# Convolution after attention: image loads on ScalarE's queue, part of the normalisation on GpSimd, all additions on VectorE

### What is the reference?

```python
x = x + _L0_conv_ref(_gn(x), ...)       # attention layer
z = _gn(x)                              # (v - mean) / sqrt(var + eps), 32 groups of 3 channels
conv = lax.conv_general_dilated(z, rhs, window_strides=(1, 1), padding='SAME',
           dimension_numbers=('NHWC', 'HWIO', 'NHWC'), feature_group_count=96)   # 5x5 depthwise
x = x + ((conv * alpha[0, 0] + bias[0, 0]) * z + z)
```

### Which lines change?

The loads of the row constants and of the 4 row groups of image n + 1 are issued by ScalarE, at groups 5, 9, 13 and 17 of image n, each behind a wait for the stores of that row group of image n - 1. The sync engine only stores. ScalarE makes z for the first three channels of a group and GpSimd for the fourth; VectorE makes all additions, the one of a group behind the gate of the next. TensorE waits for both parts of z.

```diff
 (sync engine)
-                with sp.Fori(0, NI // 2 - 1) as k:
+                with sp.Fori(0, NI // 2) as k:
                     for u in range(2):
-                        n = 2 * k + u
-                        finish(n, u)
-                        load_rows(n + 2, u)
-                        for r in range(PR):
-                            sp.wait_ge(out_stored[r], 16 * NWB * (n + 1))
-                            load(n + 2, u, r)
-                for u in range(2):
-                    finish(NI - 2 + u, u)
+                        finish(2 * k + u, u)
 (ScalarE)
+                NEXT_AT = {5: 0, 9: 1, 13: 2, 17: 3}
+                def step(n, u, k, ahead):
+                    act.wait_ge(y_in[u], 16 * (1 + PR) * (k + 1))
                     for g in range(NCG):
+                        if ahead and g in NEXT_AT:
+                            r = NEXT_AT[g]
+                            act.wait_ge(out_stored[r], 16 * NWB * n)
+                            if r == 0:
+                                load_rows(nc.scalar, n + 1, 1 - u)
+                            load_image(nc.scalar, n + 1, 1 - u, r)
                         act.wait_ge(gated, BANKS + NCG * n + g - 2)
-                        for i in range(CG):
+                        for i in range(ZA):          # ZA = 3
 ...
 (TensorE)
                             pe.wait_ge(z_ready, NCG * n + g + 1)
+                            pe.wait_ge(z_ready_pool, NCG * n + g + 1)
 ...
 (VectorE, behind the gate of group g)
-                            if g - 1 in DVE_ADDS:
-                                dve.wait_ge(gated, BANKS + NCG * n + g)
-                                add_group(nc.vector, u, g - 1, added_dve)
+                            if g:
+                                add_group(n, u, g - 1)
+                        add_group(n, u, NCG - 1)
 (GpSimd)
-                        for g in POOL_ADDS:
-                            pool.wait_ge(gated, BANKS + NCG * n + g + 1)
-                            add_group(nc.gpsimd, u, g, added_pool)
+                        pool.wait_ge(y_in[u], 16 * (1 + PR) * (k + 1))
+                        img = y_img[u][:, :].rearrange("p (b c) -> p c b", c=C)
+                        for g in range(NCG):
+                            pool.wait_ge(gated, BANKS + NCG * n + g - 2)
+                            pool.sem_inc(z_turn, 1)
+                            for i in range(ZA, CG):
+                                c = CG * g + i
+                                zz = nc.gpsimd.tensor_scalar(z[g % 3][:, i, :], img[:, c, :], rows[u][:, 1, c:c + 1],
+                                                             rows[u][:, 2, c:c + 1], ALU.mult, ALU.add)
+                            zz.then_inc(z_ready_pool, 1)
```

More of the change, by code:

```diff
@@ L120, in attention_then_conv @@
         rows_mm, rows_evac, rows_stored = sem("rows_mm"), sem("rows_evac"), sem("rows_stored")
+        z_turn = sem("z_turn")
         band_in, band_copied = [sem("band_in0"), sem("band_in1")], [sem("band_copied0"), sem("band_copied1")]
         y_in = [sem("y_in0"), sem("y_in1")]
-        z_ready, conv_done, gated, added_dve, added_pool, out_stored = (
-            sem("z_ready"), sem("conv_done"), sem("gated"), sem("added_dve"), sem("added_pool"),
+        z_ready, z_ready_pool, conv_done, gated, added_dve, out_stored = (
+            sem("z_ready"), sem("z_ready_pool"), sem("conv_done"), sem("gated"), sem("added_dve"),
             [sem(f"out_stored{r}") for r in range(PR)])
@@ L984, in attention_then_conv @@
             v = [phase_c.enter_context(nc.sbuf_tensor(f"gated_z{u}", [128, CG, BLK], F32)) for u in range(3)]
-            POOL_ADDS = [g for g in range(NCG) if g % 3]
-            DVE_ADDS = [g for g in range(NCG) if g % 3 == 0]
+            ZA = 3
             HALVES = ((slice(64, 128), 0), (slice(0, 64), NWB))
@@ L997, in conv_bank, with load_rows, load_image @@
                 return (bk(3), bk(4), bk(5), bk(6))[g % BANKS]
+            def load_rows(queue, n, u):
+                queue.dma_start(rows[u][:, :, :].rearrange("p s c -> p (s c)"),
+                                rows_dram[bass.ds(n + 1, 1), :, :].rearrange("a p c -> (a p) c")).then_inc(y_in[u], 16)
+            def load_image(queue, n, u, r):
+                queue.dma_start(y_img[u][PC * r:PC * r + PC, :],
+                                y_patch[bass.ds(n + 1, 1), r, :, :, :, :].rearrange("a w b v c -> (a w) (b v c)")
+                                ).then_inc(y_in[u], 16)
             block = phase_c.enter_context(nc.Block())
@@ L1009, in _ @@
                                  ).then_inc(band_in[i % 2], 16)
[L1011 to L1019, removed]
                 def store(n, u, r):
@@ L1034, in _ @@
                     sp.wait_ge(band_copied[u], 2)
-                    load_rows(u, u)
+                    load_rows(sp, u, u)
                     for r in range(PR):
-                        load(u, u, r)
+                        load_image(sp, u, u, r)
                 def finish(n, u):
-                    sp.wait_ge(added_dve, 1 + len(DVE_ADDS) * (n + 1))
-                    sp.wait_ge(added_pool, 2 + len(POOL_ADDS) * (n + 1))
+                    sp.wait_ge(added_dve, 3 + NCG * (n + 1))
                     for r in range(PR):
                         store(n, u, r)
-                with sp.Fori(0, NI // 2 - 1) as k:
+                with sp.Fori(0, NI // 2) as k:
                     for u in range(2):
-                        n = 2 * k + u
-                        finish(n, u)
-                        load_rows(n + 2, u)
-                        for r in range(PR):
-                            sp.wait_ge(out_stored[r], 16 * NWB * (n + 1))
-                            load(n + 2, u, r)
-                for u in range(2):
-                    finish(NI - 2 + u, u)
+                        finish(2 * k + u, u)
                 for r in range(PR):
@@ L1064, in _ @@
                                          ACT.Copy, scale=alpha_col).then_inc(band_copied[0], 1)
-                def step(n, u):
-                    act.wait_ge(y_in[u], 16 * (1 + PR) * (k_of(n, u) + 1))
+                NEXT_AT = {5: 0, 9: 1, 13: 2, 17: 3}
+                def step(n, u, k, ahead):
+                    act.wait_ge(y_in[u], 16 * (1 + PR) * (k + 1))
                     img = y_img[u][:, :].rearrange("p (b c) -> p c b", c=C)
                     for g in range(NCG):
+                        if ahead and g in NEXT_AT:
[4 more added lines that the diff above has]
+                            load_image(nc.scalar, n + 1, 1 - u, r)
                         act.wait_ge(gated, BANKS + NCG * n + g - 2)
-                        for i in range(CG):
+                        for i in range(ZA):
                             c = CG * g + i
@@ L1076, in step @@
                         zz.then_inc(z_ready, 1)
[L1078 to L1082, removed]
+                step(0, 0, 0, False)
+                with act.Fori(0, NI // 2 - 1) as k:
+                    step(2 * k + 1, 1, k, True)
+                    step(2 * k + 2, 0, k + 1, True)
+                step(NI - 1, 1, NI // 2 - 1, False)
             @block.tensor
@@ L1101, in _, with add_group @@
                             mm.then_inc(conv_done, 1)
-            def add_group(engine, u, g, done):
+            def add_group(n, u, g):
+                nc.vector.wait_ge(gated, BANKS + NCG * n + g + 1)
                 part = y_img[u][:, :].rearrange("p (b c) -> p c b", c=C)[:, CG * g:CG * g + CG, :]
-                engine.tensor_tensor(part, v[g % 3][:, :, :], part, ALU.add).then_inc(done, 1)
+                nc.vector.tensor_tensor(part, v[g % 3][:, :, :], part, ALU.add).then_inc(added_dve, 1)
             @block.vector
@@ L1113, in _ @@
                                             alpha_col, None, ALU.mult).then_inc(band_copied[1], 1)
-                nc.vector.memset(v[0][:, :, :], 0.0).then_inc(added_dve, 1)
+                for q in range(3):
+                    nc.vector.memset(v[q][:, :, :], 0.0).then_inc(added_dve, 1)
                 for g in range(BANKS):
@@ L1121, in _ @@
                             dve.wait_ge(conv_done, NCG * n + g + 1)
[L1123 to L1126, removed]
+                            dve.wait_ge(added_dve, NCG * n + g + 1)
                             nc.vector.scalar_tensor_tensor(
@@ L1129, in _ @@
                                 gate_one[:, :], z[g % 3][:, :, :], ALU.add, ALU.mult).then_inc(gated, 1)
-                            if g - 1 in DVE_ADDS:
-                                dve.wait_ge(gated, BANKS + NCG * n + g)
-                                add_group(nc.vector, u, g - 1, added_dve)
+                            if g:
+                                add_group(n, u, g - 1)
+                        add_group(n, u, NCG - 1)
             @block.gpsimd
             def _(pool):
-                for q in (1, 2):
-                    nc.gpsimd.memset(v[q][:, :, :], 0.0).then_inc(added_pool, 1)
                 with pool.Fori(0, NI // 2) as k:
```

### Where does the old version spend its time?

How to read it: one execution, slowest core, us unless ns; L and a number is a source line. 1 busy time by engine, 2 the same in 40 slices (tenths; PEclk the granted TensorE clock), 3 DMA queues, 4 the chain that set the end, 5 groups by cost and what they waited for, 6 DMA issues and landing times. The chain is left out here.

```text
span 9480.6 us, 301322 instructions
## 1 busy us (share of the span) xinstructions
PE 8270.1 (87%) x102736; PEld 6953.9 (73%) x102736; DVE 6990.8 (74%) x14306; ACT 6257.1 (66%) x14899; POOL 2286.2 (24%) x2140
## 2 busy tenths in 40 slices
PE   7999999999999999999999999999999577777776
PEld 6777777777777777777777777777777466666665
DVE  7888888888888888888888888888888444444343
ACT  5666666666666666666666666666666477777776
POOL 1211111111111111111111111111121155544444
PEclk9999999999999999999999999999999789888888
DMA  3222222222222222222222222222222488888887
GB/s 120 72 67 70 67 69 68 69 66 67 69 67 68 67 68 69 68 69 68 66 70 68 67 68 68 69 70 67 69 72 56 126 179 178 180 179 176 174 180 160
DMA packets 1097165, 874.35 MB, mean 92 GB/s; under 512 B 958885, under 2 KB 981976, under 8 KB 1091844
## 3 DMA queue, kind: packets, MB, share of 16 engines
q1 hardware_dynamic: 1092868, 850.63, 37.1%
q0 software_dynamic: 3584, 13.69, 0.4%
HBM read 509.56 MB, written 355.49 MB: 91 GB/s over the span
## 5 line engine op out<-in xcount | busy, mean ns | idle before, releaser
L420 POOL TENSOR_TENSOR t_sb<-t_sb,mx 113x441 f32<-113x441 f32 (+1 forms) x1536 | 1275.8, 844 | 5690.4 <-DVE mx L664 5690.4
L1097 PE MATMUL bank<-z,band 128*64 128x112 f32 x24576 | 1415.9, 272 | 580.0 <-ACT z L1074 439.7
L1097 PEld LDWEIGHTS bank<-z,band 128*64 128x64 f32 x24576 | 1276.0, 144 | 719.9 <-ACT z L1074 566.1
L1074 ACT ACTIVATE z<-y_img,rows 128x116 f32<-128x116 f32 x3072 | 1482.0, 583 | 452.7 <-DMA y_img<-y_patch 396.6
L487 ACT ACTIVATE p<-t_sb 113x294 f32<-113x294 f32 (+1 forms) x1536 | 646.1, 421 | 1550.5 <-POOL t_sb L420 1537.9
L801 PE MATMUL ps_scores<-k_sb,q_sb 96*49 96x147 f32 x16384 | 1308.8, 301 | 116.7 <-issue 115.0
L1127 DVE SCALAR_TENSOR_TENSOR gated_z<-bank,small,z 128x464 f32<-128x464 f32 x768 | 538.1, 701 | 1145.5 <-PE bank L1097 1133.9
L1106 POOL TENSOR_TENSOR y_img<-gated_z,y_img 128x464 f32<-128x464 f32 x512 | 955.4, 1893 | 1024.1 <-DVE gated_z L1127 1023.9
L801 PEld LDWEIGHTS ps_scores<-k_sb,q_sb 96*49 96x49 f32 x16384 | 1029.6, 129 | 215.3 <-issue 210.5
L657 DVE TENSOR_TENSOR t_sb<-ps_scores,bias_sb 113x441 f32<-113x441 f32 (+1 forms) x1536 | 859.1, 559 | 195.3 <-PE ps_scores L801 184.8
L832 PEld LDWEIGHTS bank<-v,pt 113*49 113x49 f32 x16384 | 790.7, 126 | 205.7 <-issue 111.6
(11 more groups left out here) (92 smaller groups left out, 13685.0 us busy)
## 6 DMA issues: line engine op xcount, KB each, us to landing
y_img<-y_patch SPq DMA_DIRECT2D x128, 1392.0 KB, 21.8
out<-y_img SPq DMA_DIRECT2D x512, 294.0 KB
xres<-in_x SPq DMA_DIRECT2D x485, 252.0 KB
xin<-in_x SPq DMA_DIRECT2D x470, 252.0 KB
y_patch<-y_strip SPq DMA_DIRECT2D x1152, 70.9 KB
y_patch<-y_strip SPq DMA_DIRECT2D x384, 73.5 KB
y_patch<-y_strip SPq DMA_DIRECT2D x288, 60.8 KB
xres<-in_x SPq DMA_DIRECT2D x485, 34.1 KB
```

What stands on the lines that cost most here:

```text
L420: nc.gpsimd.tensor_tensor(t_sb[0:PAIRP, p0:p1], t_sb[0:PAIRP, p0:p1], mx[0:PAIRP, p0:p1].unsqueeze(3).broadcast_to([PAIRP, p1 - p0, NH, TOK]),
L1074: zz = nc.scalar.activation(z[g % 3][:, i, :], img[:, c, :], ACT.Identity, bias=rows[u][:, 2, c:c + 1], scale=rows[u][:, 1, c:c + 1])
L1097: mm = nc.tensor.matmul(conv_bank(g)[rows_, BLK * i + b0:BLK * i + b0 + OUTB], band[:, block, CG * g + i, rows_], z[g % 3][:, i, NWB * blo ...
```

### How long did it take before?

| what | value |
|---|---|
| median of 3 runs | 9482.13 us (9482.08 to 9495.17) |
| profiled execution, its own time | 9482.5 us |
| its span | 9480.6 us |
| busy in the span | PE 87%, PEld 73%, DVE 74%, ACT 66%, POOL 24% |
| convolution stage | the last 8 of 40 slices |
| POOL additions, line 1106 | 512, mean 1893 ns |
| z on ACT, line 1074 | 3072, mean 583 ns |
| image loads `y_img<-y_patch` | 128 of 1392.0 KB, median 21.8 us from issue to landing |
| stores `out<-y_img` | 512 of 294.0 KB |

### Did it help?

Slower: a run takes 2.0% more time than it did.

| kernel | median | ratio to before (95% interval) |
|---|---|---|
| before | 9482.1 us (4 runs, 9458.8 to 9495.17) | |
| with the change | 9669.85 us (4 runs, 9656.12 to 9677.52) | 1.0199 (1.0176 to 1.0222) |

The change made the kernel 2% slower, 188 us; the interval lies clear of 1. The profiled execution took 9677.5 us, its span 9675.7 us.

The account below looks back on a forecast made before the run. The prediction bounded the convolution stage by DMA work, 51 us an image, and TensorE, 49 us. With imperfect overlap it took 54.5 us, 6.2 less; over 32 images 198 us, so 9482 - 198 = 9284 us, range 9200 to 9410.

Parts of the forecast that it names:

- I take 54.5 us an image: Convolution stage: forecast time of an image, 6.2 us less than before, from floors of 51 us (DMA) and 49 us (TensorE).
- ScalarE waits in order for each quarter's stores: ScalarE's stream, convolution stage: a reason given why the floors won't overlap perfectly, within 54.5 us an image; no separate size.
- run beside the other stores: Convolution stage transfers: loads following each quarter's stores start some 20 us earlier for the first quarter, beside the remaining stores.
- The DMA floor: DMA engines, convolution stage: transfer work of 51 us an image that early loads cannot beat, since the bytes stay the same.
- The compute terms: Convolution stage, an image: ScalarE 34.7 us plus about 5 for issuing loads, VectorE 42.7, TensorE 44.3 plus 4.7 of issue waits.
- the compute's floor: TensorE, convolution stage: the longest compute engine at 49 us an image, 44.3 us of work plus 4.7 us of issue waits.
- The strongest other way: Convolution stage: loads slow stores, last quarter's land at 45 us, ScalarE held at group 17; 66 us an image, 9650 us; slower 0.08.

### Why was the prediction wrong?

I forecast 9284 us (9200 to 9410), with 0.87 for faster; measured were 9669.85 us.

**Main cause.** The loads beside the stores crowd them: stores alone move 164 GB/s, beside a load 53 to 67, with stretches of standstill. And since the load of each quarter of an image waits for that quarter's stores in ScalarE's own stream, ScalarE stands still until the crowded stores have landed, 22.6 us an image, and TensorE and VectorE with it (TensorE waits 20.4 us an image for z). The next stores wait for this compute. So an image costs 49 us from its predecessor's first store to its own last load issue, and 18 to 19 us for the seven groups of channels left and their last additions: 67.3 us in place of 60.7. The first link is shown: with a seventh of the bytes loaded and all waits kept, the waits of ScalarE ahead of its loads fall from 22.6 to 5.3 us an image. The second stands in ScalarE's rows, and with the same early loads issued by the sync engine, outside ScalarE's stream, the kernel takes 9301.5 us, 0.982 of before; that run also takes the loads off the second queue, so what each of the two is worth stays open. ScalarE's loads alone, with the compute divided as before, cost 2.4%.

**The step that failed** is "I take 54.5 us an image". It added 3.5 us to the larger of two floors, 51 us of DMA work and 49 us of TensorE, as if the two could run side by side. The waits ahead of ScalarE's loads, at groups 5 to 17 of 24, chain them: the stores must land before the compute may go on, and the compute must end before the next stores start. The prediction named the wait ("ScalarE waits in order for each quarter's stores") and priced it within the 3.5 us; it costs 22.6 us.

**That loads "run beside the other stores"**: they do, and the first quarter's starts about 20 us earlier, as forecast (9.5 us after the first store in place of 28.9), but at the stores' cost. The last quarter's stores landed 49.2 us after the first store was issued, where they take 31.9 us with a seventh of the bytes loaded. I overlooked that the trace before had this price, as an estimate: there the last quarter's stores, alone, had landed after about 32 us, and loads alone moved 4.49 MB in 20 us, so one of 1.43 MB takes about 6.3 us of all engines. Three loads ahead of the last stores make 32 + 19 = 51 us, near the 49.2 measured: a load beside stores costs them about its own time alone.

**The DMA floor** of 51 us was not reached, and no run tests it with all bytes loaded (the nearest takes 56.1 us an image). The DMA work is much as forecast, 49 us an image (0.73 of 67.3), but the DMA share fell to 0.73, as hardly anything moves between the landing of an image's last load and the next stores (4 GB/s from 8320 to 8328 us).

**The compute terms** held roughly. VectorE's instructions sum to 42.6 us an image (42.7 forecast), ScalarE is busy for 36.1 (34.7 forecast without issue), and TensorE's work and issue waits, forecast at 44.3 + 4.7, came to 46.3 + 0.6. With a seventh of the bytes loaded an image takes 47.2 us, near the 49 forecast as the compute's floor, though at a higher clock of TensorE (0.93 in place of 0.82). The division of z and of the additions alone makes the kernel 0.6% faster, so it is not the cause of the loss.

**The strongest other way**, that loads slow the stores and ScalarE is held at its last load, had the right mechanism and nearly the right size: last quarter landed at 45 us (measured 49.2), 21 us left (measured 18 to 19), 66 us an image and 9650 us (measured 67.3 and 9669.85). Its two errors partly cancel, so the closeness of the total is in part luck. What was wrong was its chance, 0.08. The Trainium skill bears on it: "DMA: Bandwidth & Descriptors", section "Issuing engines are not separate DMA queues", says that transfers from different issuers interleave on the same 16 engines and that a second issuer saves only issue time. These traces agree that the engines are shared: the loads on a second queue took from the stores, whose rate fell from 164 GB/s to 67 and 53.

**Experiments that missed.** With all loads at group 23 the kernel took 9705.2 us: ScalarE no longer waits for stores, but the loads begin only as the image ends, and it waits 27 us an image for them. With the loads at groups 13 to 22 it took 9505.3 us: still 12.9 us an image of waiting for stores (211.3 us in 1000), and 6.2 us for loads. None of the three places tried beats the kernel before: in ScalarE's stream an early load crowds the stores and holds ScalarE, a late one is waited for.

### What carries over to other kernels?

A transfer that must wait for another belongs into a stream that has nothing else to do; in the stream of an engine that computes, its wait stops the compute, and if the compute feeds the transfer waited for, the two become one loop and their times add. Before giving loads and stores a queue each, add to the stores' time what the loads beside them take alone, as the estimate above does, and compare their sizes of record: here stores of 377-byte records lost 59 and 68% of their rate to loads of 44.5 KB records, though no run shows that the size of the record, and not the bytes, does it. And when a forecast has "they will overlap" in it, price the chain in which they do not, and ask which wait instruction would make it so.

### What did the runs show of the hardware?

The granted clock of TensorE falls where ScalarE's waits ahead of its loads leave TensorE idle. Windows of the changed kernel (stretch, length, busy time of PE, PEld, DVE, ACT and POOL, clock, DMA share, GB/s) before such a wait, behind it (PE had stood idle for 7.3 us), and at an image's end:

```profile
8266.00:8268.00 2.00, 1.42 (x30) 1.20 (x26) 2.00 (x3) 0.00 (x0) 1.42 (x2) 1.00 0.80 165
8274.00:8276.00 2.00, 1.29 (x14) 1.29 (x16) 0.00 (x0) 2.00 (x6) 0.00 (x0) 0.50 1.13 294
...
8320.00:8328.00 8.00, 7.02 (x148) 6.81 (x143) 8.00 (x12) 7.68 (x15) 5.98 (x5) 1.00 0.02 4
```

It is 1.00 (2.4 GHz) before and 0.50 (1.2 GHz) behind the idle stretch. Over the stage it fell from 0.89 to 0.82, and the mean matmul rose from 273 to 291 ns; TensorE's busy time an image rose with it from 44.3 to 46.3 us. With a seventh of the bytes loaded, and so short waits, the clock was 0.93.

Stores stand still beside a load. In the 3 us from 8290 to 8293 of the changed kernel 16 records of a load moved and none of a store; with three loads in flight (the loads at groups 13 to 22) 27 store records moved beside 32 load records in 6 us, 0.01 MB, and the last store took 24.51 us to land.

Store issue is slowed as well: a store that the sync engine issues in 1.6 us (median) took up to 8.3 us beside ScalarE's loads, up to 10.5 us in the kernel before, where one queue carried both, and up to 18.3 us with three loads in flight. Between 7950 and 9000 us, before and after the change, no store issue without records of a load in flight took over 2.8 us. That the issue is held back because the transfers ahead drain slowly fits this, but is not shown.
